# A Mamba stage of a decoder kernel: one more C product on GpSimd, the carry added by ScalarE, silu(z) in one session, and the steps between the scans moved

## The chip, the core and the metric

One core of one Trainium2 chip runs the whole decoder in one launch. The metric is the device time of the launch in microseconds, the median of several runs.

## What is computed

The reference is a two-layer decoder on x of shape (2, 1024, 256). Its first block is a stack of four Mamba blocks; the change touches these alone. Cut to that:

```python
for i in range(4):
    h = layer_norm(x, norm_w[i], norm_b[i])
    u, z = split(h @ in_w, 2)                    # 512 channels each
    u = silu(conv4(u) + cb)                      # causal, four taps
    dbl = u @ xw
    dt = softplus(dbl[..., :64] @ dtw + dtb)
    Bm, Cm = dbl[..., 64:80], dbl[..., 80:96]    # 16 states
    A = -exp(A_log)
    # for every channel e and state n, along the sequence:
    #   h = exp(dt * A) * h + (dt * u) * Bm ;  y += h * Cm
    y = y + u * Dp
    x = x + (y * silu(z)) @ ow
```

After it come cross-attention, a mixture of experts, self-attention, a second cross-attention and a routed feed-forward; none of that code is changed.

## The kernel before

Each engine runs a list of instructions written out by hand (functions `sync`, `pool`, `scalar`, `vector`, `tensor` of `mamba`); semaphores tie the lists. The work is cut in 16 segments g: four blocks, two batch rows, two halves of 512 positions. An even segment is the first half of a sequence and starts from a state of zero; an odd one is the second half and starts from the last state of the segment before it, kept in `carry`. Segments 3, 7 and 11 are called fourth segments here: during them the diagonal matrices of the next block's convolution taps are made.

A segment has 64 units p = 0 to 63, one for each pair of a channel group m (128 channels on the partitions) and a state n. Units 0 to 31 hold groups 0 and 1, units 32 to 63 groups 2 and 3; unit p of a half has n = p // 2. Every unit takes five steps, each 512 columns wide:

- GpSimd, the drive: dt·u times the row of B, into one of 8 slots (line 573). The slot is free once the scan of the unit 8 back has run.
- ScalarE, the decay: exp(A·dt) into one of 4 PSUM slots (line 745), free once the unit 4 back has been multiplied by C. In an even segment it first copies that unit's last column into `carry` (line 743).
- VectorE, the scan (line 850), in place over the decay. Its start value is the constant 0.0 in an even segment and the column of `carry` in an odd one.
- The product with the row of C: on VectorE (line 825), right behind the next unit's scan; for states n in `POOL_N`, 4 and 12, on GpSimd (line 547), in its list `LATE` = 4 units further on, from a scan that wrote to SBUF. It goes into one of 6 slots.
- TensorE transposes the product and adds it up in PSUM (line 977).

Between the units stand the steps that prepare segment g + 1 and finish g - 1, each at a unit named by a number: on GpSimd the last steps of softplus, in three parts for each channel group: `remainder` (line 527), `logarithm` (lines 533 and 535) and `dt_times_u` (line 541); for groups 0 and 1 of the next segment they stand at units 58 to 63, for groups 2 and 3 of the running segment at 8 to 18. On ScalarE: `gate_u` and `gate_z`, the two silu steps, at units 23 and 31, each with a table load ahead and one behind it (back to exp and ln); `step` and `exponential` at 43 to 50; `rounded_part` (lines 670 and 672), `normalize`, copies out of PSUM. On VectorE: `gate`, `statistics`, `shifts` (line 804) and `add_out`. Nothing may start before its unit's step in the same list, so a number that comes too early or too late holds up an engine.

## Time and profile before

| | us |
|---|---|
| median of 3 runs (4451.09 to 4454.35) | 4452.46 |
| the profiled execution | 4443.49 |
| span of its trace | 4441.7 |
| recurrent stage in it: first scan's start to last scan's end | 1887.39 |
| VectorE busy in that stage | 1805.51 |
| ScalarE busy | 1299.11 |
| GpSimd busy | 1561.08 |

Busy time counts overlapping instructions of one engine once. The stage is 42% of the span; behind it VectorE has further phases that this code does not touch.

### The profile page before, as it was taken

How to read it: one execution, taken by the hardware profiler on the slowest of the kernel's cores; microseconds unless marked ns; L12 is line 12 of the kernel's file. 1: busy time of each engine (PE TensorE's matmuls, PEld its weight loads, DVE VectorE, ACT ScalarE, POOL GpSimd, SP SyncE). 2: the span in 40 equal slices, each digit the busy share in tenths (PEclk: the TensorE clock that was granted, in tenths of full speed). 3: DMA queues.
4: the chain of work that ended last, by engine and by line, in shares of the span. 5: the costliest groups of instructions: out<-in, count | busy, mean ns of one | idle time of the engine just before them, and what ended most of it. 6: DMA issues, size and time to landing. Idle time of an engine off the chain costs nothing. (4 is left out here: it accounts for less than half of the span.)

```text
span 4441.7 us, 51793 instructions
## 1 busy us (share of the span) xinstructions
PE 3586.6 (81%) x16912; PEld 2317.5 (52%) x16912; DVE 2932.9 (66%) x4817; ACT 2047.9 (46%) x3671; POOL 1945.3 (44%) x1944
## 2 busy tenths in 40 slices
PE   6878888887888888748967888798479999777998
PEld 3455555555555555534433333687234445666898
DVE  3999999999999999983566663312455552255333
ACT  5767676767666767643342444121114444222100
POOL 5888888888889888841011111111501110001310
PEclk8888888888888888769977898799779999887999
DMA  4655555555555555530015320454532210000000
GB/s 124 147 142 155 136 151 144 144 150 143 149 142 153 144 148 144 147 89 21 0 50 83 51 36 14 137 191 148 139 96 48 48 34 10 17 0 19 10 24 29
DMA packets 317211, 417.64 MB, mean 94 GB/s; under 512 B 102881, under 2 KB 149532, under 8 KB 316700
## 3 DMA queue, kind: packets, MB, share of 16 engines
q1 hardware_dynamic: 313212, 404.29, 35.1%
q0 software_dynamic: 3744, 10.23, 0.8%
q8 instruction: 126, 2.06, 0.2%
q14 instruction: 129, 1.06, 0.1%
HBM read 377.62 MB, written 34.34 MB: 93 GB/s over the span
## 5 line engine op out<-in xcount | busy, mean ns | idle before, releaser
L850 DVE TENSOR_TENSOR_SCAN psum<-psum,arena 128x512 f32<-128x512 f32 x896 | 1114.4, 1251 | 59.0 <-ACT psum L745 27.1
L573 POOL TENSOR_TENSOR arena<-arena 128x512 f32<-128x512 f32 x1024 | 1092.8, 1095 | 89.8 <-DVE psum L850 88.5
L977 PE MATMUL psum<-base,arena 128*128 128x128 f32 x4096 | 728.3, 324 | 343.7 <-DVE arena L825 342.0
L977 PEld LDWEIGHTS psum<-base,arena 128*128 128x128 f32 x4096 | 557.3, 165 | 638.2 <-DVE arena L825 530.4
L745 ACT ACTIVATE psum<-arena 128x512 f32<-128x512 f32 x1024 | 703.1, 689 | 370.4 <-DVE arena L825 345.1
L825 DVE TENSOR_TENSOR arena<-psum,arena 128x512 f32<-128x512 f32 x896 | 607.2, 678 | 7.8 <-PE psum L977 7.8
L1272 DVE TENSOR_REDUCE arena<-psum 128x1 f32<-128x512 f32 (+3 forms) x768 | 403.2, 555 | 193.4 <-PE psum L1335 132.1
L1226 POOL TENSOR_SCALAR_AFFINE_SELECT arena<-arena 128x256 f32<-128x256 f32 x256 | 104.1, 408 | 825.1 <-ACT arena L1251 495.8
L1361 PE MATMUL psum<-arena 128*32 128x512 f32 (+7 forms) x1536 | 383.5, 512 | 18.8 <-DVE arena L1300 11.9
L1247 ACT ACTIVATE arena<-psum 128x1024 f32<-128x1024 f32 (+3 forms) x256 | 217.1, 862 | 264.2 <-PE psum L1400 174.9
L1332 PE MATMUL psum<-arena 96*128 96x512 bf16 (+3 forms) x768 | 263.8, 364 | 59.5 <-DVE arena L1272 45.1
L283 POOL TENSOR_TENSOR rounded<-arena,rounded 128x512 fp32r<-128x512 f32 (+1 forms) x45 | 79.5, 1769 | 453.2 <-DVE rounded L279 453.2
L547 POOL TENSOR_TENSOR arena<-arena 128x512 f32<-128x512 f32 x128 | 162.8, 1272 | 223.2 <-DVE arena L850 223.2
L919 PE MATMUL psum<-arena 128*128 128x512 f32 x512 | 240.7, 615 | 2.3 <-POOL arena L519 2.3
L289 PE MATMUL psum<-rounded 128*128 128x256 f32 (+1 forms) x704 | 215.7, 306 | 13.6 <-DVE arena L2995 7.6
L1400 PE MATMUL psum<-arena 99*128 99x512 bf16 (+3 forms) x768 | 198.4, 346 | 21.2 <-DMA arena<-arena 12.0
L290 PE MATMUL psum<-rounded 128*128 128x256 f32 (+1 forms) x704 | 215.2, 306 | 0.0
L291 PE MATMUL psum<-rounded 128*128 128x256 f32 (+1 forms) x704 | 215.0, 305 | 0.0
L1332 PEld LDWEIGHTS psum<-arena 96*128 96x128 bf16 x768 | 76.3, 101 | 249.5 <-DVE arena L1272 182.4
L1361 PEld LDWEIGHTS psum<-arena 128*32 128x32 f32 (+1 forms) x1536 | 119.2, 131 | 133.5 <-issue 86.8
L850 DVE TENSOR_TENSOR_SCAN arena<-psum,arena 128x512 f32<-128x512 f32 x128 | 159.3, 1245 | 18.1 <-ACT psum L745 18.1
L743 ACT ACTIVATE arena<-psum 128x1 f32<-128x1 f32 x448 | 74.5, 166 | 206.1 <-DVE arena L825 198.0
(343 smaller groups left out, 6156.3 us busy)
## 6 DMA issues: line engine op xcount, KB each, us to landing
arena<-mb_bc_rows SPq DMA_DIRECT2D x512, 512.0 KB, 4.9
arena<-L_ffn_w SPq DMA_DIRECT2D x79, 512.0 KB, 5.4
arena<-f_parts SPq DMA_DIRECT2D x96, 128.0 KB, 7.1
arena<-l_parts SPq DMA_DIRECT2D x96, 128.0 KB, 6.4
l_v<-arena SPq DMA_DIRECT2D x16, 512.0 KB, 3.7
arena<-l_v SPq DMA_DIRECT2D x32, 256.0 KB, 4.3
f_parts<-arena SPq DMA_DIRECT2D x24, 256.0 KB, 2.4
l_parts<-arena SPq DMA_DIRECT2D x24, 256.0 KB, 2.4
```

Of the source, the lines that this page charges most:

```text
L289: eng.matmul(dst, a[0], b[0], start=first, stop=False)
L290: eng.matmul(dst, a[0], b[1], start=False, stop=False)
L573: eng.tensor_tensor(drive[:, u % RD, :], dtu[:, g % 2, m, :], bc_sb[:, v % RB, 0, :], ALU.mult)\
L745: eng.activation(ps[:, DECAY + u % ND, :], dt[:, g % 2, m, :], ACT.Exp, scale=a_neg[:, g // 4 % 2, m, n:n + 1]).then_inc(decay_ready, 1)
L825: eng.tensor_tensor(hc[:, u % RW, :], state(u), bc_sb[:, u // 2 % RB, 1, :], ALU.mult).then_inc(weighted, 1)
L850: eng.tensor_tensor_scan(states_of(u), state(u), drive[:, u % RD, :], first, ALU.mult, ALU.add).then_inc(scanned, 1)
L919: mm = eng.matmul(bank(k), tap_diag[:, m, tap, :], u_in[:, m, tap:tap + BANK], start=tap == 0, stop=tap == KC - 1)
L977: mm = eng.matmul(ps[:, Y + k % 2, t * P:(t + 1) * P], hc[:, k % RW, t * P:(t + 1) * P], sh.ident, is_transpose=True, start=False, stop=of ...
L1247: eng.activation(ex[:, u % RE, :, 0:widths[0]], ps[:, bank:bank + 2, 0:widths[0]], ACT.Exp, scale=scale).then_inc(s["exped"], 2)
L1272: eng.tensor_reduce(mx[:, kc, t, h:h + 1], ps[:, A0 + u % 2, 0:w], AX_X, ALU.max)\
L1332: mm = eng.matmul(ps[:, bank, 0:w], qs[i % SLOTS][0:STACK, h, t * P:(t + 1) * P], ks[i % SLOTS][0:STACK, h, kc * BANK:kc * BANK + w], star ...
L1361: mm = eng.matmul(ps[rows, ACC + o % 2, first:BANK], v[:, i % 2, kt, h, :], ex[:, n % RE, k, 0:w], start=kt == 0, stop=kt == 4 * qc + 3)
```

## The change

`POOL_N` becomes (2, 5, 8): in each half six units instead of four have their C product on GpSimd: 4, 5, 10, 11, 16 and 17 (and 36 and so on), in place of 8, 9, 24 and 25. In odd segments ScalarE, after each decay, waits for it, for the drive and for `carried`, and writes decay·carry + drive into the drive's first column (a new instruction, line 751 of the changed code); the scan then starts from 0.0 and waits for `seeded`. `gate_z` handles a segment's whole z in one instruction at unit 3, between two table loads of its own; the sessions for `gate_u` stand at 24 and 32. The softplus steps of groups 2 and 3 move to units 17, 18, 19 and 22, 23, 24. `rounded_part` of these groups moves to 10 and 15, of the next segment to 52 and 53; `deviation` from 46 to 43, `statistics` and `aggregate` one unit earlier, `shifts` from 48 to 44. Nearly all else moves one unit later.

```diff
@@ -369,6 +369,7 @@
+    seeded = sh.sem("mb_seeded")
@@ -421,7 +422,7 @@
-    POOL_N, LATE = (4, 12), 4
+    POOL_N, LATE = (2, 5, 8), 4
@@ -574,17 +575,17 @@
-            if p == 8:
+            if p == 17:
                 remainder(g, 2)
-            elif p == 10:
+            elif p == 18:
                 logarithm(g, 2)
-            elif p == 12:
+            elif p == 19:
                 dt_times_u(g, 2)
-            elif p == 14:
+            elif p == 22:
                 remainder(g, 3)
-            elif p == 16:
+            elif p == 23:
                 logarithm(g, 3)
-            elif p == 18:
+            elif p == 24:
                 dt_times_u(g, 3)
@@ -682,11 +683,11 @@
-        def gate_z(f, half):
+        def gate_z(f):
             for t in range(TS - 2, TS):
                 wait_taken(eng, use(f, ZP + t))
-            tiles = sz[:, f % 2, :, half * 2 * P:(half + 1) * 2 * P]
-            eng.activation(tiles, tiles, ACT.Silu).then_inc(z_ready, 1)
+            eng.activation(sz[:, f % 2], sz[:, f % 2], ACT.Silu).then_inc(z_ready, 1)
+            exp_tables()
@@ -744,40 +743,45 @@
             eng.activation(ps[:, DECAY + u % ND, :], dt[:, g % 2, m, :], ACT.Exp,
                            scale=a_neg[:, g // 4 % 2, m, n:n + 1]).then_inc(decay_ready, 1)
-            if p in (1, 7):
-                rounded_part(g, 2 + p // 7)
-            if f < SEGS and p in (51, 52):
-                rounded_part(f, p - 51)
+            if g % 2:
+                eng.wait_ge(decay_ready, u + 1)
+                eng.wait_ge(drive_ready, u + 1)
+                eng.wait_ge(carried, g // 2 * UNITS + p + 1)
+                first = drive[:, u % RD, 0:1]
+                eng.activation(first, state(u)[:, 0:1], ACT.Identity, scale=carry[:, n, m:m + 1], bias=first).then_inc(seeded, 1)
+            if g and p == 3:
+                gate_z(g)
+            if p in (10, 15):
+                rounded_part(g, 2 + (p - 10) // 5)
+            if f < SEGS and p in (52, 53):
+                rounded_part(f, p - 52)
             if f + 1 < SEGS:
-                if p == 46:
+                if p == 43:
                     deviation(f + 1)
...
-                elif p in (23, 31):
-                    gate_u(f, (p - 23) // 8)
-                elif p == 32:
+                elif p in (24, 32):
+                    gate_u(f, (p - 24) // 8)
+                    exp_tables()
+                elif p == 33:
                     next_head(f)
...
-                elif p in (43, 45, 47, 49):
-                    step(f, (p - 43) // 2)
                 elif p in (44, 46, 48, 50):
-                    exponential(f, (p - 44) // 2)
...
+                    step(f, (p - 44) // 2)
+                elif p in (45, 47, 49, 51):
+                    exponential(f, (p - 45) // 2)
...
-            if p in (23, 31):
-                if g:
-                    gate_z(g, (p - 23) // 8)
-                exp_tables()
...
@@ -845,9 +849,8 @@
             if g % 2:
-                eng.wait_ge(carried, g // 2 * UNITS + p + 1)
-            first = 0.0 if g % 2 == 0 else carry[:, n, m:m + 1]
-            eng.tensor_tensor_scan(states_of(u), state(u), drive[:, u % RD, :], first,
+                eng.wait_ge(seeded, g // 2 * UNITS + p + 1)
+            eng.tensor_tensor_scan(states_of(u), state(u), drive[:, u % RD, :], 0.0,
                                    ALU.mult, ALU.add).then_inc(scanned, 1)
@@ -855,14 +858,14 @@
-                elif p == 48:
+                elif p == 44:
                     shifts(f + 1)
-            if g > 0 and p in (50, 52):
-                add_out(g - 1, (p - 50) // 2)
+            if g > 0 and p in (51, 53):
+                add_out(g - 1, (p - 51) // 2)
```

The moved table numbers of ScalarE and TensorE that are left out of this diff (`copy_u`, `copy_gated`, `normalize`, `copy_z`, the projections) are each one unit later, a few not at all.

**First place: GpSimd, from the product of unit 9 (before) to the drives after unit 18**, in segment 0. L573 is a drive, L547 a product with C, L527 the remainder, L533 and L535 the logarithm, L541 dt times u.

```order
L547 TENSOR_TENSOR arena<-arena 128x512
L573 TENSOR_TENSOR arena<-arena 128x512
L527 TENSOR_TENSOR arena<-arena 128x512
L573 TENSOR_TENSOR arena<-arena 128x512 x2
L533 TENSOR_TENSOR arena<-arena 128x512
L535 TENSOR_TENSOR arena<-arena 128x512
L573 TENSOR_TENSOR arena<-arena 128x512 x2
L541 TENSOR_TENSOR arena<-arena 128x512
L573 TENSOR_TENSOR arena<-arena 128x512 x10
```

In the changed code, where these are lines 574, 548, 528, 534, 536 and 542, from the product of unit 10 to the drive of unit 20:

```order
L548 TENSOR_TENSOR arena<-arena 128x512
L574 TENSOR_TENSOR arena<-arena 128x512
L548 TENSOR_TENSOR arena<-arena 128x512
L574 TENSOR_TENSOR arena<-arena 128x512 x2
L528 TENSOR_TENSOR arena<-arena 128x512
L574 TENSOR_TENSOR arena<-arena 128x512
L534 TENSOR_TENSOR arena<-arena 128x512
L536 TENSOR_TENSOR arena<-arena 128x512
L574 TENSOR_TENSOR arena<-arena 128x512
L542 TENSOR_TENSOR arena<-arena 128x512
L574 TENSOR_TENSOR arena<-arena 128x512
L548 TENSOR_TENSOR arena<-arena 128x512
```

and right on, to the drives after unit 24:

```order
L574 TENSOR_TENSOR arena<-arena 128x512
L548 TENSOR_TENSOR arena<-arena 128x512
L574 TENSOR_TENSOR arena<-arena 128x512
L528 TENSOR_TENSOR arena<-arena 128x512
L574 TENSOR_TENSOR arena<-arena 128x512
L534 TENSOR_TENSOR arena<-arena 128x512
L536 TENSOR_TENSOR arena<-arena 128x512
L574 TENSOR_TENSOR arena<-arena 128x512
L542 TENSOR_TENSOR arena<-arena 128x512
L574 TENSOR_TENSOR arena<-arena 128x512 x16
```

Before, the product of unit 9 was the last one until unit 28, and four softplus instructions stood behind it; now eight softplus instructions and four products share units 14 to 24.

**Second place: ScalarE, around the first session of an odd segment** (segment 1). L745 is the decay, L635 `gate_u` with its table load, L689 `gate_z`, L638 the load back to exp and ln.

```order
L745 ACTIVATE psum<-arena 128x512 x5
L635 ACT_TABLE_LOAD
L635 ACTIVATE arena<-psum,arena 128x512 x2
L689 ACTIVATE arena<-arena 128x4x256
L638 ACT_TABLE_LOAD
L745 ACTIVATE psum<-arena 128x512 x8
```

And changed (L744 decay, L751 the carry added to the drive, L636, L639), from unit 22:

```order
L744 ACTIVATE psum<-arena 128x512
L751 ACTIVATE arena<-psum,arena 128x1
L744 ACTIVATE psum<-arena 128x512
L751 ACTIVATE arena<-psum,arena 128x1
L636 ACT_TABLE_LOAD
L636 ACTIVATE arena<-psum,arena 128x512 x2
L639 ACT_TABLE_LOAD
L744 ACTIVATE psum<-arena 128x512
L751 ACTIVATE arena<-psum,arena 128x1
```

The session has lost `gate_z`, and before it and behind it every decay is followed by an instruction that waits for GpSimd's drive of the same unit.

## Rows read from the trace of the kernel before

**Rows 1.** Windows: length, PE, PEld, DVE, ACT, POOL busy, clock, DMA; stage, even, odd, fourth.

```profile
71.61:1959.00 1887.39, 1518.19 (x6638) 990.35 (x6639) 1805.51 (x2137) 1299.11 (x2400) 1561.08 (x1452) 0.84 0.55 144
779.96:896.22 116.26, 96.73 (x426) 62.98 (x425) 111.03 (x135) 87.83 (x185) 97.36 (x89) 0.85 0.54 146
661.00:779.96 118.96, 99.36 (x426) 64.28 (x425) 115.39 (x135) 77.89 (x123) 97.41 (x89) 0.83 0.53 142
896.22:1020.81 124.59, 99.43 (x426) 63.49 (x425) 115.79 (x135) 78.40 (x125) 104.53 (x109) 0.83 0.54 148
```

**Rows 2.** Timeline of VectorE, even segment: start, us, instruction [idle before, releaser].

```profile
576.49 1.22 DVE L850 TENSOR_TENSOR_SCAN psum<-psum,arena 128x512 f32<-128x512 f32 x1
577.62 0.67 DVE L825 TENSOR_TENSOR arena<-psum,arena 128x512 f32<-128x512 f32 x1
578.21 1.22 DVE L850 TENSOR_TENSOR_SCAN psum<-psum,arena 128x512 f32<-128x512 f32 x1
```

**Rows 3.** Timeline of VectorE, odd segment.

```profile
669.32 1.28 DVE L850 TENSOR_TENSOR_SCAN psum<-psum,arena 128x512 f32<-128x512 f32 x1
670.50 0.68 DVE L825 TENSOR_TENSOR arena<-psum,arena 128x512 f32<-128x512 f32 x1
671.10 1.28 DVE L850 TENSOR_TENSOR_SCAN psum<-psum,arena 128x512 f32<-128x512 f32 x1
```

**Rows 4.** Timeline of ScalarE, even segment, a table session after unit 23.

```profile
580.96 1.28 ACT L635 ACT_TABLE_LOAD   x1
...
583.41 1.06 ACT L689 ACTIVATE arena<-arena 128x1024 f32<-128x1024 f32 x1
584.48 1.28 ACT L638 ACT_TABLE_LOAD   x1
```

**Rows 5.** Timeline of VectorE, the same moment.

```profile
586.70 1.23 DVE L850 TENSOR_TENSOR_SCAN arena<-psum,arena 128x512 f32<-128x512 f32 x1 [1.54 <-ACT psum L745]
```

**Rows 6.** Timeline of GpSimd, even segment: softplus steps, and a product of its own.

```profile
569.26 1.28 POOL L533 TENSOR_TENSOR arena<-arena 128x512 f32<-128x512 f32 x1
...
571.84 2.15 POOL L573 TENSOR_TENSOR arena<-arena 128x512 f32<-128x512 f32 x2
573.94 1.27 POOL L541 TENSOR_TENSOR arena<-arena 128x512 f32<-128x512 f32 x1
575.16 10.56 POOL L573 TENSOR_TENSOR arena<-arena 128x512 f32<-128x512 f32 x10
588.01 1.28 POOL L547 TENSOR_TENSOR arena<-arena 128x512 f32<-128x512 f32 x1 [2.29 <-DVE arena L850]
```

**Rows 7.** Timeline of GpSimd, fourth segment: taps between the drives.

```profile
450.24 1.48 POOL L519 TENSOR_TENSOR arena<-base,arena 128x128 f32<-128x128 f32 x4
```

**Rows 8.** Timeline of VectorE, unit 63 of an even segment.

```profile
658.74 1.23 DVE L850 TENSOR_TENSOR_SCAN psum<-psum,arena 128x512 f32<-128x512 f32 x1 [1.17 <-POOL arena L573]
```

**Rows 9.** Timeline of ScalarE, even segment, `step` of unit 43, `rounded_part` of 51 and of 52.

```profile
619.78 0.67 ACT L657 ACTIVATE arena<-psum,arena 128x512 f32<-128x512 f32 x1
...
636.13 0.61 ACT L670 ACTIVATE arena<-arena 128x512 f32<-128x512 f32 x1
...
638.22 0.61 ACT L670 ACTIVATE arena<-arena 128x512 f32<-128x512 f32 x1
```

**Rows 10.** Groups by line and form, start to 2000 us: count | busy, mean ns | idle before.

```profile
L745 ACT ACTIVATE psum<-arena 128x512 f32<-128x512 f32 x1024 | 703.1, 689 | 370.4 <-DVE arena L825 345.1 <-POOL arena L533 8.1
...
L743 ACT ACTIVATE arena<-psum 128x1 f32<-128x1 f32 x448 | 74.5, 166 | 206.1 <-DVE arena L825 198.0 <-POOL arena L535 6.6
...
L682 ACT ACTIVATE arena<-psum 128x512 f32<-128x512 f32 x64 | 37.1, 580 | 7.9 <-PE psum L908 7.7
...
L689 ACT ACTIVATE arena<-arena 128x1024 f32<-128x1024 f32 x32 | 33.7, 1056 | 0.0
...
L623 ACT ACTIVATE arena<-psum,arena 128x512 f32<-128x512 f32 x32 | 24.4, 762 | 0.6 <-PE psum L883 0.6
...
L804 DVE SCALAR_TENSOR_TENSOR arena<-arena 128x4 f32<-128x4 f32 x16 | 8.6, 536 | 57.8 <-ACT arena L613 57.8
```

More of the change, by code:

```diff
@@ L721, in scalar @@
             copy_z(0, m)
-        for half in range(2):
-            gate_z(0, half)
-        exp_tables()
+        gate_z(0)
         deviation(1)
@@ L758, in scalar @@
                     rows(f, (p - 6) // 2)
[L759 to L763 removed]
+                elif p in (12, 14, 17, 19):
+                    copy_u(f, (12, 14, 17, 19).index(p))
+                elif p in (24, 32):
+                    gate_u(f, (p - 24) // 8)
+                    exp_tables()
+                elif p == 33:
                     next_head(f)
[L765 removed]
+                elif p == 35 and f % 4 == 0:
                     decays_of(f // 4)
[L767 removed]
+                elif p == 38:
                     rows_of_x(f)
[L769 to L770 removed]
                 elif p in (44, 46, 48, 50):
[L772 to L780 removed]
+                    step(f, (p - 44) // 2)
+                elif p in (45, 47, 49, 51):
+                    exponential(f, (p - 45) // 2)
+                elif p in (57, 59, 61, 63):
+                    copy_z(f, (p - 57) // 2)
+            if p in (40, 42):
+                copy_gated(g, (p - 40) // 2)
             elif g and p in (9, 11):
@@ L809, in gate @@
             eng.wait_ge(added_up, g * UNITS + (half + 1) * HALF - 1 + q)
-            eng.wait_ge(z_ready, 2 * g + half + 1)
+            eng.wait_ge(z_ready, g + 1)
             tiles = sz[:, g % 2, :, m * P:(m + 1) * P]
@@ L984, in tensor @@
                     in_projection(f, (p - 6) // 2)
-                elif p in (14, 16, 21, 22):
-                    convolve(f, (14, 16, 21, 22).index(p))
+                elif p in (14, 16, 22, 23):
+                    convolve(f, (14, 16, 22, 23).index(p))
                 elif p == 30:
                     x_projection(f)
-                elif p in (37, 39, 41, 43):
-                    dt_projection(f, (p - 37) // 2)
-                elif p in (50, 52, 54, 56):
-                    z_projection(f, (p - 50) // 2)
+                elif p in (38, 40, 42, 44):
+                    dt_projection(f, (p - 38) // 2)
+                elif p in (51, 53, 55, 57):
+                    z_projection(f, (p - 51) // 2)
             if p in (34, 36):
@@ L996, in tensor @@
                 turn_gated(g - 1, 2 + (p - 3) // 2)
-            elif g > 0 and p in (45, 47):
-                out_projection(g - 1, (p - 45) // 2)
+            elif g > 0 and p in (46, 48):
+                out_projection(g - 1, (p - 46) // 2)
         for m in (2, 3):
```

19 lines of the change are left out of this document (5 added, 14 removed).

## The prediction

> **What bounds it now.** I read the windows of the recurrent stage first, then VectorE's timeline, then the other engines at its waits. The stage takes 1887.4 us, and VectorE is busy for 1805.5 of them, GpSimd for 1561.1, ScalarE for 1299.1 [rows 1]. So VectorE sets the pace, and what it waits, 82 us, is the rest. The same rows give three kinds of segment: even, 116.3 long with 5.2 of waiting; odd, 119.0 with 3.6; fourth, 124.6 with 8.8.
>
> Starts give the price of each piece. Even: scan to product 1.13, product to scan 0.59, so 1.72 a unit [rows 2]. Odd: 1.18 or 1.19 to the product, 1.78 a unit, and the scan itself lasts 1.28 instead of 1.22 [rows 3]; the two scans differ in their start value alone, constant or column. GpSimd: a drive 1.05 (ten in 10.56), a dt·u 1.22 to 1.23 (573.94 to 575.16), and a remainder or a product, of the same form and length, as much, a logarithm of two instructions 2.58 (569.26 to 571.84) [rows 6]. A group of four taps lasts 1.48 [rows 7]; 1.43 of it is added, as the next instruction starts 0.05 before an end.
>
> **What VectorE saves.** Four more units of 64 lose their product: 4 x 0.59 = 2.4 us in each segment. In an odd segment 64 scans lose 0.06: 3.8 us. Over 16 and 8 segments that is 38 + 31 = 69 us, if nothing takes its place.
>
> **GpSimd, units 14 to 25, even segment.** GpSimd runs up to 8 units ahead, but a product of its own must wait for its scan: it starts 1.31 after that scan's start (586.70 [rows 5] to 588.01 [rows 6]). So each product sets its lead back to 4 units. Let scan 10 start at 0. GpSimd is there by 0.9 (product 4 also started 1.31 behind its scan, which was 9.14 before scan 10, and two products and six drives take 8.76), starts the product at 1.31, and then has, up to the end of drive 19, two products, five drives, a remainder and a logarithm: 2 x 1.23 + 5 x 1.05 + 1.23 + 2.58 = 11.52. Scan 19 can start 0.14 behind that, at 12.97. VectorE by itself, with no products of 10, 11, 16 and 17, comes at 5 x 1.72 + 4 x 1.13 = 13.12: just in time, as at the same place before. But behind it stand dt·u, drive 20 (15.25 against 14.84: wait 0.4), product 16 and drive 21, product 17 and drive 22, remainder and drive 23 (each pair 2.28 against 1.72: 0.56 each), logarithm and drive 24 (3.63: wait 1.9), dt·u and drive 25 (0.56). Sum: 4.6 us in every segment. In a fourth segment four groups of taps come in between, and now nothing covers them: 4 x 1.43 = 5.7 more. Before, a fourth segment waited 8.8 - 3.6 = 5.2 more than another odd one.
>
> **What goes.** The wait of 1.17 at unit 63 [rows 8], with a second one of 0.4 behind it. GpSimd's last products now stand at unit 53 instead of 61. From scan 48 on, 1.31, two products, eleven drives, two remainders, two logarithms and one dt·u bring it to 24.2 at the end of drive 63; VectorE, with two `add_out` and the missing products counted, comes at 25.8.
>
> **The sessions of ScalarE.** From the first load to the end of the last one 4.8 us pass [rows 4], and scan 24 waits 1.54 [rows 5], so about 3.3 are covered. Without `gate_z` (583.41 to 584.48, 1.07) 3.8 are left: wait 0.5 at unit 33, and at unit 25 none in even segments, since GpSimd already holds VectorE there. The new session at unit 3: 4.8 - 1.2 for two `gate_u` - 1.1 + 1.9 for 2048 columns (1.06 for 1024 [rows 10], 0.85 more) is 4.6 with its start-up. At units 1 and 2 VectorE has the two `gate` products, 0.59 each, which cover 1.2 more: 3.3 + 1.2 = 4.5, no wait (0 to 0.3); odd, where the added instruction (below) costs 0.3 of the cover and the carries of the last four units are still copied, 0.7. Here a rule speaks against the change. The trace's load takes 1.28 us [rows 4]. The Trainium skill, ScalarE: Activation LUTs, Rules for kernel authors, says to budget some 2.7 us for each switch of set; by that the session would be 2.8 longer. The row's load decides; the rule becomes a rival below.
>
> **The added instruction.** No row shows it. Nearest below: a copy of one column, 0.17 [rows 10]. Above it: what scale and bias columns add to a 512-column instruction, 762 - 580 = 0.18 [rows 10], once or twice: 0.35 or 0.53. I take 0.35, since the 0.18 holds both columns. The Trainium skill, ScalarE: Activation LUTs, What ACT_TABLE_LOAD costs, has 186 ns plus 93 ns for each pointer operand; by that it would be 0.37 and the sum the same. Behind it, on ScalarE, is the next decay, and it waits for GpSimd's drive. A unit then costs ScalarE 0.99 (0.69 for the decay to end [rows 10], 0.03, 0.27 to the next start) against 0.83 in an even one (0.20 for the copy, 0.63 to the next start), and a scan starts 0.4 later after a late drive.
>
> This bites at unit 24 of odd segments. Drive 24 is late, so the add of unit 24 is, and the session behind it cannot start before. Scan 25 comes 3.8 + 1.1 (decay and add) - 0.1 = 4.8 after scan 24 instead of 1.72: 3.1, of which drive 25 already cost 0.6. With 0.4 for the first late add: 4.6 + 0.4 + 2.5 = 7.5 us. At unit 33 the adds leave 3.0 of 3.3 covered: 0.9.
>
> **ScalarE's crowd.** Units 44 to 51 of `step` and `exponential` took 16.35, of it 0.43 `deviation` [rows 9], which now stands before them: so 15.9 for eight, and 2.1 for the ninth with `rounded_part` (636.13 to 638.22). VectorE was not held there: two sessions at 1.54 and the 1.17 and 0.4 at the end are 4.7 of its 5.2. Now products 42, 43, 48 and 49 are gone in this very place. Let scan 42 start at 0. ScalarE starts on unit 44 at 0.1, has issued its decay by 0.95, and 15.9 + 2.1 later that of unit 53, done at 19.0. VectorE needs for scans 43 to 53 seven times 1.72, four times 1.13, one `add_out` of 0.59, 17.15, and 0.5 for `shifts` (mean 536 ns [rows 10]): wait 1.4. In odd segments nine units cost 0.16 more and the add itself comes before the scan: wait 3.0.
>
> **Sum.** Even: 111.0 - 2.4 + 4.6 + 0.5 + 1.4 = 115.1, so -1.1. Odd: 115.4 - 2.4 - 3.8 + 0.7 + 7.5 + 0.9 + 3.0 = 121.3: +2.3. Fourth: 115.8 - 6.2 + 12.1 + 5.7 = 127.4: +2.8. Segment 0 had short sessions and has no `add_out` to cover the crowd: +1.6. The last has neither session nor crowd: -1.2. Seven even, four odd, three fourth: -7.7 + 9.2 + 8.4 + 1.6 - 1.2 = **+10 us**. The 69 us saved turn into waits. The profiled execution took 4443.5, so 4454 for one like it; the median of the runs lies 9.0 above it, so 4463 there. TensorE and the DMA queue follow one unit later as before and cost nothing: TensorE is busy 80% to 84% of a segment [rows 1] and has six slots of products to lag in; the rows of B and C are loaded 8 pairs of units ahead by DMA queues that are busy for 0.53 to 0.54 of the time [rows 1]. The product of a GpSimd unit comes 4 units late, and 8 pairs are 16 units.
>
> **Rivals.**
> - *Faster.* ScalarE's crowd is covered after all. The point that decides is unit 53: has ScalarE's decay ended before VectorE comes? For it: the before shows no wait there in regular segments, and TensorE may hold VectorE anyway. Against: 19.0 to 17.65. Price: 8 x 1.4 + 7 x 3.0 = 32 us less, 4431; half of it, 4447, is no change.
> - *Cheap add.* At 0.17 the odd segments lose 2.0 less each: 14 us, 4449, no change.
> - *Slower still.* Product 10 also needs unit 4 added up, which TensorE does behind unit 8: up to 0.9 later than I said. Times 16: 14 us, 4477. With an add of 0.53, 4490.
> - *The change doesn't do what it says.* The 0.06 is not from the start column and stays: +31, 4494.
> - *A table load that costs twice.* 15 sessions x 2.6 = 39: 4502. The Trainium skill's page above is its reason; the row is against it.
>
> **Chances.** My forecast with its near neighbours, 4450 to 4475: 0.50. Crowd covered wholly or in part, or a cheap add: 0.34. Slower still 0.11, the last two 0.05. A measurement of this kernel tells about 0.2%, 9 us, from no change. Below 4443.5: 0.27; between: 0.28; above 4461.4: 0.45. Range 4436 to 4487: the lower end holds most of the covered crowd, the upper one most of the late product.
>
> **What would show it.** Right: scans of odd segments at 1.22; VectorE's waits at units 20 to 25, released by GpSimd's drive, 4.6 us even; 7 or more in odd ones with the largest at unit 25, released by ScalarE; nothing at 63; waits at 50 to 53. Wrong: waits at 20 to 25 under 3 us, an added instruction of 0.2 or less, no wait at 53, or one behind unit 3 above 1.5.

## The result, and the profile after

The changed kernel takes 4509.84 us (median of 4 runs, 4504.57 to 4518.47) against 4451.77 for the kernel before: a ratio of 1.0126, with a 95% interval from 1.0095 to 1.0158. It is slower, by 1.3%. I had said 4463, and the range ended at 4487.

The profiled execution took 4508.03 us, 64.5 more than the one before. The recurrent stage accounts for all of it: 1953.15 us instead of 1887.39 [rows 1], 65.8 more, where I had predicted 10. Windows of the stage, of segments 6 (even), 5 (odd) and 7 (fourth), in the columns of rows 1:

```profile
73.78:2026.93 1953.15, 1528.57 (x6640) 999.06 (x6640) 1752.55 (x2073) 1478.46 (x2923) 1637.56 (x1516) 0.82 0.51 140
808.16:928.14 119.98, 97.46 (x428) 63.62 (x428) 110.19 (x132) 89.94 (x185) 102.58 (x93) 0.83 0.51 143
684.00:808.16 124.16, 98.53 (x422) 63.21 (x420) 110.08 (x131) 99.39 (x188) 101.77 (x93) 0.82 0.49 136
928.14:1058.83 130.69, 100.83 (x422) 64.38 (x420) 110.18 (x131) 99.39 (x190) 108.91 (x113) 0.80 0.51 141
```

VectorE has 53 us less to do and the stage is 66 longer: its waiting went from 82 us to 201. VectorE in segment 6, at units 19 to 25, then at unit 51, the first `add_out`, unit 63 and the first scan of the next segment (answers to [rows 2, 5, 8]):

```profile
839.33 1.23 DVE L853 TENSOR_TENSOR_SCAN psum<-psum,arena 128x512 f32<-128x512 f32 x1 [0.86 <-ACT psum L744]
...
841.60 1.23 DVE L853 TENSOR_TENSOR_SCAN psum<-psum,arena 128x512 f32<-128x512 f32 x1 [0.46 <-POOL arena L574]
...
852.04 1.23 DVE L853 TENSOR_TENSOR_SCAN psum<-psum,arena 128x512 f32<-128x512 f32 x1 [1.81 <-POOL arena L574]
...
854.32 1.23 DVE L853 TENSOR_TENSOR_SCAN psum<-psum,arena 128x512 f32<-128x512 f32 x1 [0.46 <-POOL arena L574]
...
901.05 1.23 DVE L853 TENSOR_TENSOR_SCAN psum<-psum,arena 128x512 f32<-128x512 f32 x1 [0.74 <-ACT psum L744]
...
903.69 0.69 DVE L823 TENSOR_TENSOR base<-base,psum 128x512 f32<-128x512 f32 x1 [0.82 <-PE psum L948]
...
925.40 1.23 DVE L853 TENSOR_TENSOR_SCAN psum<-psum,arena 128x512 f32<-128x512 f32 x1 [1.14 <-POOL arena L574]
...
928.14 1.23 DVE L853 TENSOR_TENSOR_SCAN psum<-psum,arena 128x512 f32<-128x512 f32 x1 [0.92 <-ACT arena L751]
```

The wait of 0.46 stands at units 20, 21, 22, 23 and 25. Each wait costs 0.1 more than its bracket, because back to back an instruction starts 0.09 before the end of the one ahead (577.62 against 577.71 in [rows 2]), and behind a wait it cannot: at units 20 to 25 that is 4.1 + 0.6 = 4.7, and 4.6 was predicted. Those at unit 19, at `add_out`, at unit 63 and at the next first scan were not predicted. The one at unit 19 is put down to ScalarE in the row, but the decay that ends there (839.32) is that of unit 21; the decay of unit 19 ended at 837.15. What came last is GpSimd's drive of unit 19:

```profile
838.13 1.09 POOL L574 TENSOR_TENSOR arena<-arena 128x512 f32<-128x512 f32 x1
```

`add_out` waits for TensorE's `out_projection` itself. What unit 63 and the next first scan hang on shows on GpSimd, in the second half of the same segment:

```profile
880.54 5.29 POOL L574 TENSOR_TENSOR arena<-arena 128x512 f32<-128x512 f32 x5
888.53 1.27 POOL L548 TENSOR_TENSOR arena<-arena 128x512 f32<-128x512 f32 x1 [2.70 <-PE psum L980]
889.76 1.09 POOL L574 TENSOR_TENSOR arena<-arena 128x512 f32<-128x512 f32 x1
892.43 1.27 POOL L548 TENSOR_TENSOR arena<-arena 128x512 f32<-128x512 f32 x1 [1.58 <-PE psum L980]
893.66 5.31 POOL L574 TENSOR_TENSOR arena<-arena 128x512 f32<-128x512 f32 x5
900.23 1.27 POOL L548 TENSOR_TENSOR arena<-arena 128x512 f32<-128x512 f32 x1 [1.27 <-PE psum L980]
901.47 1.09 POOL L574 TENSOR_TENSOR arena<-arena 128x512 f32<-128x512 f32 x1
904.67 1.28 POOL L548 TENSOR_TENSOR arena<-arena 128x512 f32<-128x512 f32 x1 [2.12 <-PE psum L980]
```

and on TensorE (L980 adds up products, four instructions each; L938 is `dt_projection`, L948 `out_projection`):

```profile
883.56 2.07 PE L938 MATMUL psum<-arena 64*128 64x512 f32 x2
885.57 2.82 PE L980 MATMUL psum<-base,arena 128*128 128x128 f32 x12
888.32 2.07 PE L938 MATMUL psum<-arena 64*128 64x512 f32 x2
890.32 1.97 PE L980 MATMUL psum<-base,arena 128*128 128x128 f32 x8
...
897.27 2.82 PE L980 MATMUL psum<-base,arena 128*128 128x128 f32 x12
899.88 3.76 PE L948 MATMUL psum<-arena 128*128 128x256 f32 x16
903.49 1.04 PE L980 MATMUL psum<-base,arena 128*128 128x128 f32 x8
```

Products 42, 43, 48 and 49 start within 0.15 of the end of a row of L980. The twelve instructions at 885.57 are units 39, 40 and 36, in the order of TensorE's list. With six slots product 42 goes where product 36 was; that is one of GpSimd's own, finished before 880, but TensorE adds it up only behind unit 40, by 888.4, since its list puts a product of GpSimd 4 units late and a `dt_projection` stands ahead. The next `dt_projection` stands ahead of the adding up of 37, for which product 43 waits. So GpSimd's products lie 2.70 + 1.58 + 1.27 + 2.12 = 7.7 us idle here. The groups by line and form, start to 2040 us, give the whole (columns as in rows 10):

```profile
L853 DVE TENSOR_TENSOR_SCAN psum<-psum,arena 128x512 f32<-128x512 f32 x832 | 1011.3, 1220 | 181.6 <-ACT arena L751 97.5 <-POOL arena L574 62.9 <-ACT psum L744 21.2
...
L548 POOL TENSOR_TENSOR arena<-arena 128x512 f32<-128x512 f32 x192 | 244.1, 1271 | 287.3 <-DVE arena L853 161.0 <-PE psum L980 126.3
...
L751 ACT ACTIVATE arena<-psum,arena 128x1 f32<-128x1 f32 x512 | 180.0, 352 | 186.1 <-issue 105.5 <-POOL arena L574 48.5 <-ACT psum L744 17.8
...
L823 DVE TENSOR_TENSOR base<-base,psum 128x512 f32<-128x512 f32 x31 | 21.1, 681 | 13.7 <-PE psum L948 13.7
```

GpSimd waited for TensorE for 126.3 us before its products; before the change it waited for the scans alone there:

```profile
L547 POOL TENSOR_TENSOR arena<-arena 128x512 f32<-128x512 f32 x128 | 162.8, 1272 | 223.2 <-DVE arena L850 223.2
```

### The profile page after: what moved, and what is told of

It is laid out like the page before. It is cut to its first block and busy times, and to the rows that moved or that the text cites. A ratio compares the mean times of both kernels' runs of the same rounds, so it can differ in the third digit from the quotient of the medians.

```text
span 4506.3 us, 52779 instructions
## 1 busy us (share of the span) xinstructions
PE 3590.7 (80%) x16912; PEld 2327.0 (52%) x16912; DVE 2881.2 (64%) x4753; ACT 2226.7 (49%) x4193; POOL 2021.6 (45%) x2008
## 3 DMA queue, kind: packets, MB, share of 16 engines
q14 instruction: 137, 1.12, 0.1%
## 5 line engine op out<-in xcount | busy, mean ns | idle before, releaser
L853 DVE TENSOR_TENSOR_SCAN psum<-psum,arena 128x512 f32<-128x512 f32 x832 | 1011.3, 1220 | 181.6 <-ACT arena L751 97.5
L574 POOL TENSOR_TENSOR arena<-arena 128x512 f32<-128x512 f32 x1024 | 1093.4, 1095 | 18.5 <-DVE psum L853 13.5
L980 PE MATMUL psum<-base,arena 128*128 128x128 f32 x4096 | 708.1, 319 | 360.0 <-DVE arena L829 359.5
L980 PEld LDWEIGHTS psum<-base,arena 128*128 128x128 f32 x4096 | 550.7, 162 | 641.6 <-DVE arena L829 482.7
L744 ACT ACTIVATE psum<-arena 128x512 f32<-128x512 f32 x1024 | 705.0, 689 | 95.1 <-DVE arena L829 77.4
L829 DVE TENSOR_TENSOR arena<-psum,arena 128x512 f32<-128x512 f32 x832 | 561.1, 675 | 0.0
L548 POOL TENSOR_TENSOR arena<-arena 128x512 f32<-128x512 f32 x192 | 244.1, 1271 | 287.3 <-DVE arena L853 161.0
L283 POOL TENSOR_TENSOR rounded<-arena,rounded 128x512 fp32r<-128x512 f32 (+1 forms) x45 | 79.5, 1770 | 455.6 <-DVE rounded L279 455.6
L922 PE MATMUL psum<-arena 128*128 128x512 f32 x512 | 254.7, 645 | 35.0 <-ACT arena L636 20.4
L751 ACT ACTIVATE arena<-psum,arena 128x1 f32<-128x1 f32 x512 | 180.0, 352 | 186.1 <-issue 105.5
L853 DVE TENSOR_TENSOR_SCAN arena<-psum,arena 128x512 f32<-128x512 f32 x192 | 233.0, 1214 | 9.7 <-ACT arena L751 9.6
```

The source lines that it names most:

```text
L574: eng.tensor_tensor(drive[:, u % RD, :], dtu[:, g % 2, m, :], bc_sb[:, v % RB, 0, :], ALU.mult)\
L744: eng.activation(ps[:, DECAY + u % ND, :], dt[:, g % 2, m, :], ACT.Exp, scale=a_neg[:, g // 4 % 2, m, n:n + 1]).then_inc(decay_ready, 1)
L829: eng.tensor_tensor(hc[:, u % RW, :], state(u), bc_sb[:, u // 2 % RB, 1, :], ALU.mult).then_inc(weighted, 1)
L853: eng.tensor_tensor_scan(states_of(u), state(u), drive[:, u % RD, :], 0.0, ALU.mult, ALU.add).then_inc(scanned, 1)
L922: mm = eng.matmul(bank(k), tap_diag[:, m, tap, :], u_in[:, m, tap:tap + BANK], start=tap == 0, stop=tap == KC - 1)
L980: mm = eng.matmul(ps[:, Y + k % 2, t * P:(t + 1) * P], hc[:, k % RW, t * P:(t + 1) * P], sh.ident, is_transpose=True, start=False, stop=of ...
```

## The experiments

I compare lengths of the stage in the profiled executions. One kernel that was profiled twice (e8_all and e18_all_again) gave 1829.1 and 1826.1. No kernel whose GpSimd waits for TensorE was profiled twice; within one profile their stage is regular (the even segments 2 to 12 of the changed kernel take 120.0 to 120.1 each). The code behind the stage is the same in all kernels, but took anything from 2469 to 2520 us; whole times therefore carry more noise than the stage. "Ratio" is that of the times to the kernel before, with its interval.

| run | states on GpSimd | slots | softplus of 2, 3 | added instr. | stage | ratio |
|---|---|---|---|---|---|---|
| before | 4, 12 | 6 | 8 to 18 | no | 1887.4 | 1 |
| changed | 2, 5, 8 | 6 | 17 to 24 | yes | 1953.2 | 1.0126 (1.0095 to 1.0158) |
| e1_eight_slots | 2, 5, 8 | 8 | 17 to 24 | yes | 1911.9 | 1.0072 (1.0049 to 1.0095) |
| e2_column_start | 2, 5, 8 | 6 | 17 to 24 | no | 1929.7 | 1.0131 (1.0089 to 1.0173) |
| e3_two_states | 4, 12 | 6 | 17 to 24 | yes | 1887.4 | 0.9988 (0.9965 to 1.0011) |
| e4_before_three_states | 2, 5, 8 | 6 | 8 to 18 | no | 1930.4 | 1.0124 (1.0083 to 1.0166) |
| e5_before_eight_slots | 4, 12 | 8 | 8 to 18 | no | 1882.5 | 0.9984 (0.9963 to 1.0004) |
| e6_eight_slots_spread | 2, 5, 8 | 8 | 22 to 32 | yes | 1830.2 | 0.9901 (0.9862 to 0.9941) |
| e7_eight_slots_late6 | 2, 5, 8 | 8 | 17 to 24 | yes | 1942.2 | 1.0172 (1.0146 to 1.0199) |
| e8_all | 2, 5, 8 | 8 | 22 to 32 | no | 1829.1 | 0.9863 (0.9827 to 0.9899) |
| e10_spread_six_slots | 2, 5, 8 | 6 | 22 to 32 | yes | 1873.5 | 0.9962 (0.9937 to 0.9987) |
| e11_before_added_instruction | 4, 12 | 6 | 8 to 18 | yes | 1895.8 | 1.0018 (0.9996 to 1.0040) |
| e12_four_states | 2, 5, 8, 12 | 8 | 22 to 32 | no | 1867.4 | 0.9959 (0.9930 to 0.9987) |
| e13_before_three_spread | 2, 5, 8 | 8 | 22 to 32 | no | 1829.3 | 0.9904 (0.9868 to 0.9939) |
| e14_softplus_back | 2, 5, 8 | 6 | 8 to 18 | yes | 1973.0 | 1.0199 (1.0140 to 1.0258) |
| e15_eight_apart | 1, 5, 9 | 6 | 22 to 32 | yes | 1907.0 | 1.0051 (1.0020 to 1.0083) |
| e16_eight_apart_column | 1, 5, 9 | 6 | 22 to 32 | no | 1907.4 | 1.0064 (1.0035 to 1.0093) |
| e17_before_eight_apart | 1, 5, 9 | 6 | 22 to 32 | no | 1904.8 | 1.0061 (1.0033 to 1.0090) |
| e18_all_again | 2, 5, 8 | 8 | 22 to 32 | no | 1826.1 | 0.9882 (0.9849 to 0.9915) |
| e19_eight_apart_eight_slots | 1, 5, 9 | 8 | 22 to 32 | yes | 1841.0 | 0.9894 (0.9864 to 0.9924) |

Those named "before" (e4, e5, e11, e13, e17) are edits of the kernel before; the others are edits of the changed one, with its sessions and moved steps.

**Is it the ring of six slots?**

```diff
-ARENA = 52480 - BASE
+ARENA = 53088 - BASE
-    RD, RW, RB = 8, 6, 8
+    RD, RW, RB = 8, 8, 8
```

> The changed kernel with 8 slots for the products with C instead of 6, nothing else. Theory 1, the ring of six slots: GpSimd's products are 6 units apart (4, 10, 16 and 36, 42, 48) and go into the same slot, so each waits for TensorE to add up GpSimd's product of 6 units before, which TensorE takes up 4 units late and behind its projections. With 8 slots a product never follows another of GpSimd's in a slot. It expects the 126 us that GpSimd's products wait for TensorE to fall under 10, the waits of VectorE at unit 63 (1.14) and at unit 0 of odd segments (0.92) to go, that at unit 19 to fall under 0.3, and the kernel to be 40 to 55 us faster than the changed one: 4455 to 4470. Theory 2, GpSimd simply has too much to do where it stands (12 products a segment and eight softplus steps in units 17 to 24): the waits for TensorE become waits for the scans, and the kernel gains less than 10 us, staying above 4500. Theory 3, the instruction that ScalarE adds holds up the odd segments: even segments stay at 120.0, and nothing but noise moves.

The stage lost 41.3 us. The group of GpSimd's products waits for the scans alone now, and unit 63 and the next first scan of segment 6 no longer wait (groups by line and form of the 8-slot kernel, and its GpSimd in segment 6 at product 42):

```profile
L548 POOL TENSOR_TENSOR arena<-arena 128x512 f32<-128x512 f32 x192 | 244.4, 1273 | 238.8 <-DVE arena L853 238.8
```

```profile
869.58 1.27 POOL L548 TENSOR_TENSOR arena<-arena 128x512 f32<-128x512 f32 x1 [1.53 <-DVE arena L853]
```

Theory 2 (too much work for GpSimd where it stands) said less than 10 us, theory 3 (the added instruction) none; both fell as the sole cause. The times of the runs show less, a ratio lower by 0.0054, 24 us; the profiled execution was 18 faster than its median of 4487, so 4455 to 4470 for the kernel was too good. Of the 41 us in the stage the times bear out some 24; whether the rest lay in the stage or behind it in the runs that were not profiled stays open. The same edit on the kernel before, as a control:

> The kernel before with 8 slots for the products and nothing else: the control for the 8 slots. There GpSimd's products of states 4 and 12 never follow one another in a slot, and VectorE waited for TensorE's adding up for 7.8 us in all. Both theories: the stage 0 to 8 us shorter, the kernel the same as before within 0.2%. If it gains 15 us or more, the ring of six slots held up the kernel before as well, and the gain of the changed kernel from 8 slots is not the cure of something that the change brought.

4.9 us off the stage, none that the times can tell. The ring cost nothing much until GpSimd's products moved.

**Which part of the change?**

```diff
-    POOL_N, LATE = (2, 5, 8), 4
+    POOL_N, LATE = (4, 12), 4
```

> The changed kernel with the products of states 4 and 12 on GpSimd, as before, instead of 2, 5 and 8. VectorE then has four more products a segment: +2.4 x 16 = 38 us of work. Theory 1 (slots): no two of GpSimd's products share a slot within reach, GpSimd waits for TensorE for under 10 us in all, the waits at units 63, 0 and 19 go; with the chain at 20 to 25 shortened by the two pairs of products that leave it (4.6 to 1 to 2.5), the kernel comes to 4440 to 4470, 40 to 70 faster than the changed one in spite of the 38. Theory 2 (GpSimd's load): the same direction, but the waits go because GpSimd has 4 products less; then e1 must not have gained. Theory 3: the odd segments keep all that they lost, 4500 or above.

and the other way round in the kernel before:

> The kernel before with the products of states 2, 5 and 8 on GpSimd and nothing else changed. It takes 38 us of products off VectorE. Theory 1 (slots): GpSimd's products wait for TensorE for 60 us or more, there is a wait of 2 or more at unit 63 and the next segment's first, and half or more of the 38 comes back: 4425 to 4455. Theory 2 (it is the place of the softplus steps, units 17 to 24, that costs): here they stand at 8 to 18, and the 38 us arrive: 4410 to 4420.

With the two old states the rest of the change costs nothing: the stage is that of before to the tenth. It gains nothing either: VectorE is busy 31 us less (1774.3), and waits that much more. With the three new states the kernel before loses 43.0 in the stage, as much in times as by the whole change (1.0124), and GpSimd's products wait 89.6 us for TensorE there. At 4509.35 us both expectations missed: theory 2's 4410 to 4420 for the old places of the softplus steps, and theory 1's 4425 to 4455, which had half of the 38 us come back. All of them came back, and as much again.

**The place of the softplus steps.** (in the kernel with 8 slots, then in the changed one with six)

```diff
-            if p == 17:
+            if p == 22:
                 remainder(g, 2)
-            elif p == 18:
+            elif p == 24:
                 logarithm(g, 2)
-            elif p == 19:
+            elif p == 25:
                 dt_times_u(g, 2)
-            elif p == 22:
+            elif p == 27:
                 remainder(g, 3)
-            elif p == 23:
+            elif p == 30:
                 logarithm(g, 3)
-            elif p == 24:
+            elif p == 32:
                 dt_times_u(g, 3)
```

> The changed kernel with 8 slots, and the six softplus steps of groups 2 and 3 at units 22, 24, 25, 27, 30 and 32 instead of 17, 18, 19, 22, 23 and 24. Theory A, softplus steps among GpSimd's products: a product 4 units late takes GpSimd's lead down to 4 units each time, so steps between products 10 and 17 eat into a lead of 4, while behind product 17 the lead can grow to 8. It expects the waits at units 20 to 25 of even segments (4.6 in the profile with 8 slots) to fall to 2 or less, those of odd segments with the 3.15 at unit 25 to fall by 3 to 6, so 16 x 2.5 + 8 x 1.5 = about 50 us off the stage of 1912. Theory B, GpSimd is short of time in the first half as a whole: the waits move to units 25 to 33 at the same size, and the stage stays within 10 us.

> The changed kernel with its six slots, and only the softplus steps spread (units 22, 24, 25, 27, 30, 32). With 8 slots this took the stage from 1912 to 1830, 82 us. If ring and placement are separate losses, it takes 70 to 90 off the 1953 here as well: stage 1865 to 1885, kernel 4425 to 4450, and GpSimd's products still wait for TensorE for 100 us or more. If the two feed each other (a late ring eats the same lead as the softplus steps), the gain here is larger than 90 or, where the ring alone already holds every product, under 50.

81.7 us with 8 slots, 79.7 with six: two separate losses that add up. Of the even segment's waits at 20 to 25 one of 0.60 is left, ScalarE's session at 25. I expected 50: 2.5 in an even segment and 4 in an odd one; they gave 3.8 and 6.2 to 6.6. Theory B, waits moved to units 25 to 33 at the same size, fell. The other direction, back to 8, 10, 12, 14, 16 and 18, with `rounded_part` back at units 1 and 7, since it feeds them:

> The changed kernel with the softplus steps of groups 2 and 3 back at units 8 to 18, and the two steps of ScalarE that feed them (rounded_part) back at units 1 and 7; all else as changed, six slots. Theory A (softplus steps anywhere among the products of units 4 to 17 cost the lead): the waits move from units 19 to 25 to units 13 to 19 and keep their size, the stage within 15 us of the changed one's 1953 (the kernel before with three states alone had 1930 at these places). If the move to 17 to 24 was itself the harm, the stage falls under 1920; if the move was a help, it rises above 1970.

Even segments wait at 13 to 19, as theory A said, at about the same size (5.3 us in segment 6, and 0.4 at 22, against 5.0 at 19 to 25); those from 2 to 12 average 119.6 against 120.0 (117.6 and 121.6 by turns). Odd ones grew by 2.1, fourth ones by 1.9, the last two together by 6.6: 19.8 in all, where theory A had allowed 15. So the places 17 to 24 had helped a little, unless it was the places of `rounded_part`, which this run moved as well.

**The added instruction.** Taken out of the changed kernel; the scan starts from the column again:

```diff
-            if g % 2:
-                eng.wait_ge(decay_ready, u + 1)
-                eng.wait_ge(drive_ready, u + 1)
-                eng.wait_ge(carried, g // 2 * UNITS + p + 1)
-                first = drive[:, u % RD, 0:1]
-                eng.activation(first, state(u)[:, 0:1], ACT.Identity, scale=carry[:, n, m:m + 1], bias=first).then_inc(seeded, 1)
...
+            first = 0.0 if g % 2 == 0 else carry[:, n, m:m + 1]
```

> The changed kernel without the instruction that ScalarE adds: the scans of odd segments start from the column of carry again. Theory 1 (slots) expects even segments unchanged at 120.0; in odd ones scans of 1.28 instead of 1.22 (+3.8), against it the wait at unit 25 down from 3.15 to about 0.5 (-2.6), unit 0 down from 0.9 to under 0.3 (-0.7), the crowd at units 49 to 53 down from 2.4 to under 1 (-1.5), unit 33 down by 0.4: each odd segment 1 to 2 us shorter, the kernel 4495 to 4505. My prediction's ledger: 3.8 against 2.5 + 0.4 + 0.4 + 0.7 + 1.6 = 5.6, so 1.8 less in each of eight: 14 us less, 4495. Theory 3 (the added instruction is the main loss): odd segments fall to 119 and the kernel to 4475 or less.

and, without it, in the kernel with 8 slots and spread steps; then with it in the kernel before:

> The spread kernel with 8 slots, and without the instruction that ScalarE adds (scans of odd segments start from the column of carry). Theory A and my ledger: odd segments have scans of 1.28 again (+3.8), but lose the waits for the added instruction at units 4, 24 and 25, 33 and 49 to 53 (-0.9 -2.6 -0.4 -1.5 in what is left of them): 0 to 2 us less in each of eight against the spread kernel, so the two within 16 us. Against the kernel before: 12 products a segment instead of 8 on GpSimd (-38), sessions and crowd about +20, so the kernel 10 to 30 us faster than before: 4425 to 4445. Theory B: not below 4465.

> The kernel before with the instruction that ScalarE adds in odd segments, and scans from 0.0, and nothing else. Its scans lose 0.06 each: 3.8 an odd segment, 30 us in all. Theory A (it costs only where ScalarE is behind): adds and late drives cost 0.3 to 0.4 at the sessions of units 24 and 32 each, 0.5 to 0.9 at unit 0, 0.5 to 1.5 in the crowd of units 43 to 52: odd segments 0.5 to 2 shorter, the stage 4 to 16 shorter, the kernel the same as before within 0.3%. Theory 3 (the added instruction makes the scan wait for it at every late drive, so it costs more than it saves): odd segments longer than before by 1 or more, fourth ones by 2 or more.

In the stage it costs 23.5 in the changed kernel, 8.4 in the kernel before, and 1.1 where nothing else is late. The times tell none of the three from zero (1.0131 against 1.0126 for the first), so I take only this as shown: it does not pay. The kernel of e2, expected at 4495 to 4505, took 4512. In the kernel before I had expected 4 to 16 us less; instead the even segments, which do not have the instruction, grew by 5.8 of the 8.4 together, and why stays open. It takes 0.06 off each of 512 scans, 31 us, and VectorE is busy for 1742.8 against 1770.2 in the stage of e6 and e18; waits give it all back. Where drives are late, they stand behind them; where none is, at ScalarE's sessions and crowd: segment 5 waits 6.1 us in e6 and 2.0 in e18. e8 itself, expected at 4425 to 4445, took 4390.4. In segment 5 of the changed kernel every scan from 19 to 24 is released by L751 and unit 25 waits 3.15.

**Who follows in the slot?** If the products of GpSimd are 8 units apart (states 1, 5, 9), six slots hold no two of them in reach:

```diff
-    POOL_N, LATE = (2, 5, 8), 4
+    POOL_N, LATE = (1, 5, 9), 4
```

> The changed kernel with six slots, softplus steps spread (units 22, 24, 25, 27, 30, 32), and the states of GpSimd 1, 5 and 9 instead of 2, 5 and 8: units 2 and 3, 10 and 11, 18 and 19 of each half, as many products as before but 8 units apart. Theory 1 (what holds GpSimd is its own product of 6 units before in the same slot): its products wait for TensorE for under 10 us instead of 134, the waits at units 63, 0 and 19 go, and the stage is 20 to 45 shorter than the 1873.5 of the spread kernel with states 2, 5 and 8: 1830 to 1850, kernel 4385 to 4415. Rival (it is six slots as such, TensorE being too late for anyone): the waits for TensorE stay above 60, or appear at VectorE's products, and the stage stays above 1865.

> The same without ScalarE's added instruction. By the pairs measured so far it costs or saves nothing where nothing is late (1830.2 against 1829.1), 23.5 in the changed kernel, where the drives of odd segments are late. Theory 1 with that: stage 1825 to 1850, within 12 of the run with states 1, 5 and 9 and the added instruction; kernel 4385 to 4415.

> The kernel before with states 1, 5 and 9 on GpSimd, six slots, and the six softplus steps at 22 to 32; nothing else. Theory 1 and A: the two lines that matter are which states and where the softplus steps stand, and no memory is needed: stage 1825 to 1850, within 20 of the 1829.3 that states 2, 5 and 8 gave with 8 slots; kernel 4390 to 4420. Rival: above 1865.

All three missed: 1907.0, 1907.4 and 1904.8, not 1825 to 1850. What came is the rival of the first one. GpSimd no longer waits for TensorE, but now VectorE does. The group of its products in e15, and products 17 and 25 of segment 6 there:

```profile
L829 DVE TENSOR_TENSOR arena<-psum,arena 128x512 f32<-128x512 f32 x832 | 562.1, 676 | 97.0 <-PE psum L980 96.9
```

```profile
821.58 0.69 DVE L829 TENSOR_TENSOR arena<-psum,arena 128x512 f32<-128x512 f32 x1 [1.01 <-PE psum L980]
...
836.91 0.69 DVE L829 TENSOR_TENSOR arena<-psum,arena 128x512 f32<-128x512 f32 x1 [2.00 <-PE psum L980]
```

They need the slots of 11 and 19. So my theory 1 was too narrow: it is not that GpSimd follows itself, but that a product which TensorE takes 4 units late leaves a ring of six 2 units of slack, whoever comes next. The fourth corner:

> The changed kernel with states 1, 5 and 9, softplus steps spread, and 8 slots: the run with six slots had a stage of 1907. If it is the slack of two units behind a late product, whoever follows in the slot, VectorE's 97 us of waiting for TensorE fall under 15 and the stage to 1825 to 1850, level with states 2, 5 and 8 with 8 slots (1830). If products at these units cost by their place, the stage stays above 1870.

1841.0, and VectorE's products wait for nothing, GpSimd's 7.9 us for TensorE. States by slots, with spread steps and the added instruction: 1873.5 and 1907.0 with six, 1830.2 and 1841.0 with 8. One more run had set the slack by the other number, 6 units late in 8 slots (`LATE = 6`):

> The changed kernel with 8 slots and GpSimd's products 6 units late instead of 4. Theory A (the lead that a product leaves GpSimd with is LATE units): the lead grows by two units of 1.13 to 1.72, so the waits at units 20 to 25 of even segments fall by about 3 of 4.6, and the stage by 40 to 50 us against the 1912 with 8 slots alone; TensorE's late additions then end two units later, and VectorE may wait for a slot by up to 0.5 at units 12, 18 and 24. Theory B: the waits stay, 0 to 10 us.

That missed as well, 30 worse than with `LATE = 4`, but by the same rule: the even segment's waits at 20 to 24 went, as theory A said, and the slack is again 2, with VectorE's products waiting 107.9 us (of them 107.3 for TensorE):

```profile
L829 DVE TENSOR_TENSOR arena<-psum,arena 128x512 f32<-128x512 f32 x832 | 562.8, 677 | 107.9 <-PE psum L980 107.3
```

In times this kernel is slower than the changed one, 1.0172 against 1.0126, though its profiled stage is 11 us shorter; that execution was 38 us faster than the kernel's median, so the order of these two stays open.

**How far does it go?**

> The spread kernel with 8 slots and column starts, and a fourth state on GpSimd: states 2, 5, 8 and 12, so the products of units 24 and 25 of each half as well. VectorE loses 2.4 us of work a segment, GpSimd gets 4.9 more, 107 of about 113. Theory A: products 24 and 25 stand at units 28 and 29 among the softplus steps and take the lead back to 4 there, with the steps of units 27, 30 and 32 behind them: waits of 2 to 5 at units 29 to 33, so a segment comes out 0 to 3 longer: 4390 to 4435. Theory C (what counts is GpSimd's total): with 5 us of it left a segment is still covered, and the kernel gains 20 to 38: 4355 to 4370.

> The kernel before with states 2, 5 and 8 on GpSimd, 8 slots, and the six softplus steps at 22, 24, 25, 27, 30 and 32; no session of its own for silu of z, no added instruction, no other step moved. Theory A (products, slots and the place of the softplus steps are all that matters): stage 1835 to 1850, kernel 4395 to 4415, within 20 us of the full kernel with these edits (4390); of what it lacks, the waits at the two sessions are 1.54 each instead of 0.6 and 0.66. If the moved sessions and the ScalarE steps carry part of the gain, it stays at 4430 or above.

> The best version again, unchanged: states 2, 5 and 8, 8 slots, softplus steps spread, scans of odd segments from the column of carry. Stage 1829 within 3; kernel 0.985 to 0.990 of the kernel before, so 4385 to 4410.

A fourth state costs 38 us of stage: products 24 and 25 fall among the spread steps (a wait of 1.81 at unit 31), and GpSimd is late at unit 63 again (1.18 in segment 6). It was busy for 1716.3 of the 1867.4 us, so its total was not the limit; the waits stand where its lead was short. At 4439.1 the kernel ended just above theory A's 4435, far from theory C's 4370. The kernel before with three states, 8 slots and spread steps reaches the same stage as the full kernel, 1829.3 (I had said 1835 to 1850), without the moved sessions and the other moved steps; its ratio, 0.9904, overlaps those of e8, 0.9863, and e18, 0.9882. Which of these is the fastest stays open. All of them beat both kernels: e18 takes 4404.7 us, 1.2% less than before. Its stage, in the columns of rows 1:

```profile
72.96:1899.02 1826.06, 1478.95 (x6640) 973.83 (x6640) 1770.23 (x2073) 1328.23 (x2411) 1637.40 (x1516) 0.85 0.56 149
```

VectorE is busy for 1770 of 1826 us, GpSimd for as long as in the changed kernel.

## Why the prediction was wrong

The sign was right and the size was not, and the sign was partly luck: +10 us stood against 9 us of noise, and I gave a clear loss 0.45. Two sentences failed.

- **"TensorE and the DMA queue follow one unit later as before and cost nothing", with "six slots of products to lag in".** This is the failed step. A product that TensorE takes 4 units late has 2 units to lag in, not six. It cost 41.3 us in the profiled stage (e1), 24 by the times of the runs. I had the mechanism in the rival *Slower still*, but for product 10 alone and at 0.9. Products 10 and 11 do wait in segment 6, 1.02 and 0.27, and make drive 19 late (in e1 the wait at unit 19 of that segment is gone), but the larger waits are at 42, 43, 48 and 49, up to 2.70, where `dt_projection` and `out_projection` stand ahead of the additions. I never considered that place.
- **The same sentence, on VectorE's own waits for TensorE.** In e1, the second `gate`, at unit 34, waits 1.50 in segment 6, `add_out` 0.50 and 0.20: 2.2, or 2.5 with their 0.1 each. That is the whole difference of this even segment: 117.6 against the 115.1 that I had, once the slots are out of the way. Over the stage VectorE waits 26.3 us for TensorE in e1 (`gate` 9.8, `add_out` 16.5); it waited 16.4 already before the change, and my sum had nothing for either. Over the stage e1 is 14.5 above my 1897.4, and even segments, 2.1 over on average, make most of it. The `gate`:

```profile
854.71 0.69 DVE L816 TENSOR_TENSOR arena<-psum,arena 128x512 f32<-128x512 f32 x1 [1.50 <-PE psum L980]
```

- **"What goes. The wait of 1.17 at unit 63".** It stayed, 1.14. My 24.2 for drive 63 counted GpSimd's own work; the 3.4 at products 48 and 49 came on top. With 8 slots it is gone, so the count of GpSimd's own work held.

The other terms held:

| term | predicted | measured |
|---|---|---|
| scans of odd segments | 1.22 | 1.22 |
| the added instruction | 0.35 | 0.352 |
| even, units 20 to 25 | 4.6 | 4.7 |
| odd, units 20 to 25 (segment 5) | 7.5 | 6.8 + 0.6 = 7.4 |
| session at unit 3, even and odd | 0 and 0.7 | none and 0.96 |
| unit 33, even and odd | 0.5 and 0.9 | 0.66 and 1.12 |
| crowd, even | 1.4 | 0.21 + 0.74, 0.2 more |
| crowd, odd (segment 1) | 3.0 | 2.38 in four waits, 0.4 more |
| a fourth segment over another odd one | 6.1 | 6.5; in e1 5.6 |
| odd and fourth segment in e1 | 121.3, 127.4 | 121.2, 126.9 |

The crowd's stalls came at units 49 to 51 and at 53, where I had said 50 to 53. In odd segments but the last, which has no crowd, every added instruction there starts right behind ScalarE's own decay (at unit 50 of segment 5 the decay ends at 780.12, the add starts at 780.15, and GpSimd's drive had ended at 777.27), so it is ScalarE that is behind, as I had it. Each added instruction behind a late drive released the scan, as said; I had not seen that the same happens at unit 0 (0.92), where GpSimd's late end of the segment before meets it.

Of the rivals, *Crowd covered* and *Cheap add* were refuted by the rows above, *The change doesn't do what it says* by the scans at 1.22. *A table load that costs twice* too: the Trainium skill, ScalarE: Activation LUTs, Rules for kernel authors, budgets some 2.7 us for each switch, and the trace does not agree: the sessions' loads still take 1.28, the idle time ahead of all 90 of them in the stage is 1.6 us, and the session at unit 3 of segment 6 lasts 4.5 us (4.6 in my sum), with no wait of VectorE at unit 4 behind it:

```profile
810.72 1.28 ACT L689 ACT_TABLE_LOAD   x1
812.01 1.91 ACT L689 ACTIVATE arena<-arena 128x2048 f32<-128x2048 f32 x1
813.95 1.28 ACT L639 ACT_TABLE_LOAD   x1
815.24 0.17 ACT L742 ACTIVATE arena<-psum 128x1 f32<-128x1 f32 x1
```

*Slower still* was the right mechanism, sized at 14 us where the slots cost 41.

The larger loss was in the forecast all along: what I counted behind units 18 to 25 is 16 x 4.6 + 8 x 2.9 + 3 x 5.7 = 114 us, and moving six steps took 80 of it back. That part of the sum was right, and it is why 8 slots alone (1911.9) do not bring the changed kernel below the one before.

## What to carry to other kernels

- A ring's slack is its length less the delay of its slowest user, counted in the consumer's own order of work. When a change moves which engine fills a slot, or how late, count that for every follower in the slot, and read the consumer's rows at its busiest place.
- An engine that must wait for the bound one's results gives up its lead each time (here down to the 4 units that its products come late). Side work belongs behind the last such wait, where the lead can grow again. Taking work off the bound engine brought nothing here while its helper's lead was short; and a small instruction on a third engine between a late input and the bound one can pass the delay on.

## What the runs showed of the hardware that I had not expected

- The same code behind the stage took 2469.34 us in one profiled execution at a mean granted clock of 0.89 and 2520.38 in another at 0.87 (windows from the stage's end to the end, e11, then e14; columns as in rows 1):

```profile
1967.36:4436.70 2469.34, 2007.06 (x10181) 1302.99 (x10179) 1124.05 (x2663) 710.02 (x1211) 356.80 (x443) 0.89 0.22 55
```

```profile
2045.12:4565.50 2520.38, 2061.10 (x10177) 1329.72 (x10176) 1123.43 (x2664) 712.90 (x1211) 357.96 (x443) 0.87 0.22 54
```

TensorE's busy time differs by 54 us (its weight loads by 27), that of the other three engines by under 3, so the whole time moves by 1% with TensorE's clock and busy time while the others' work stays the same. Gains of 20 us were to be judged by the stage.
- An instruction on one column with two pointer columns took 352 ns, twice a plain copy of a column [rows 10]. The Trainium skill, ScalarE: Activation LUTs, What ACT_TABLE_LOAD costs, states 186 ns for an instruction with immediate scale and bias, and about 93 more for each pointer operand. An estimate from these figures is 186 + 2 x 93 = 372; the trace is near it.
